# A four-layer graph network on one core: the first layer's square root moved off GpSimd, and the last message stage fed by four row buffers and a broadcast load

## The chip, the cores and the metric

The kernel runs on one core of one Trainium2 chip. The metric is device time in microseconds (us) of one execution; lower is better. The core has five instruction streams that run side by side and meet at semaphores: PE (TensorE, matmuls and transposes), DVE (VectorE), ACT (ScalarE), POOL (GpSimd, which here mostly issues indirect DMAs) and SP (SyncE, which issues plain DMAs).

## The reference

50000 nodes with 128 features, 25000 edges (`src`, `dst`, sorted by `dst`). Four graph layers in a row, each added to its input and normalised:

```python
x = _layernorm(x + _L0_gnn_ref(x, edge_weight, src, dst, ...))      # edge softmax, weighted sum per dst
x = _layernorm(x + _L1_gnn_ref(x, edge_index, ...))                 # the same kind, with W_out and a norm
x = _layernorm(x + _L2_gnn_ref(x, edge_index, ...))                 # three rounds on 50000 nodes + self loops
x = _layernorm(x + _L3_gnn_ref(x, edge_index, edge_attr_64, ...))   # messages, below

# _L3: row = src, col = dst
msg = jnp.concatenate([x[row], x[col], edge_attr], axis=-1)
h = jax.nn.relu(msg @ W1 + b1)
out = jax.ops.segment_sum(h @ W2 + b2, row, num_segments=x.shape[0])
```

The first layer ends, for every node that receives an edge, with `(v - mean) / sqrt(var + 1e-5)`. The last layer adds every edge's message to the row of its source node; sources are random, so the same source can occur several times.

## The kernel before

Edges lie in 25088 slots, 196 (`J`) to each of the 128 partitions; four columns of slots (`ET = 4`, 512 edges) are a group, and there are 49 groups (`EG`). The program is a row of stages, and each engine's stream is written out by hand: `skewed`, `straight` and `groups` unroll or loop over the 49 groups and give each part of a group a lag, so that several groups are in flight. What an engine does next is fixed by that order; what it waits for is a semaphore count (`hold` waits for a count that may be computed in a register).

Two stages are touched.

**The first layer's slot update** (DVE `slot_update(0)`, lines 671 to 740). For each group DVE completes the sums, divides by the softmax sum, adds the row and the bias and takes mean and variance (`aggregate`, lines 676 to 697); then `out0` (lines 703 to 710) scales by the reciprocal root. The root is made on POOL by `root` (line 1784): variance plus epsilon (line 1795), then the power -0.5 (line 1798), four values in each partition. The same POOL stream looks up, for every edge, the row of its source in a table (`look_up`, line 1780: 196 indirect DMAs that fill `gsrc`). Line 1808 alternates them: one root, then four look-ups, 49 times; the root of a group waits for the variance of that group. Ahead of this POOL issues 196 scatters into the table (line 1752), and waits for them (line 1807). Behind it POOL waits for all look-ups (line 1809) and for DVE's stores, and starts to gather rows for the second layer (lines 1824 to 1830), with which the next stage starts on all engines.

**The last message stage** (from POOL's line 1919 to its line 1942). For group g:

- SP loads the rows of the destination side (`load_raw(5)`, line 2068) and the edge attributes (`edge_attr`, line 2125); POOL gathers the source rows (`gather_last`, line 1922, four indirect DMAs at line 1735) into one of two halves of `bufa`, and may do so once PE has turned the group two before.
- DVE spreads each destination's row over its edges (`spread_rows(5)`, lines 840 and 844, one and four dependent operations), then, one group behind (`dedup`, lag 1 at line 1087), copies the four columns of source numbers out over 128 columns (line 1059). PE turns that copy; DVE compares it with the source numbers (line 1065), which gives the matrices `same`: which edges of a group share a source. The last three lines find for each edge whether it is the one that writes, and `idx_add` (line 1084) is where it writes; it waits until the additions of the group two before have landed (line 1083).
- PE turns 16 blocks of 128 columns (`turn_inputs`, lines 1667 to 1670: source rows, destination rows, attributes, source numbers), ACT copies them out of PSUM, PE multiplies by the two weight matrices (`hidden`, `messages`), with ACT in between, and multiplies the messages by `same` (`sums`). ACT copies the sums out (line 1370, seen as line 1105 in the trace).
- POOL adds them to the result in DRAM with four indirect DMAs (line 1939), having waited for ACT, for `idx_add` and for the additions of the group before to land; then it gathers for group g + 3.

PE's order within a step s is `turn_inputs(s)`, `messages(s-1)`, `hidden(s)`, `sums(s-1)`.

## Time and profile before

| | |
|---|---|
| Time, median of three runs | 5124.2 us (5112.9 to 5139.24) |
| The profiled execution | 5110.76 us, its span 5109.0 us |
| Busy over the span | POOL 70%, DVE 65%, PE 49%, ACT 40% |
| Slot update of the first layer | 1513.8 to 1913 us |
| Last message stage | 4132 to 4890 us |

The profile is of one execution. A shares-of-busy figure is an average over stages with different limits, so the two stages are read by themselves: a timeline lists each engine's instructions in order of time with the idle time before them and what ended it, a table of waits sums these, and a table by stage gives the busy time of each engine in a stretch. Line numbers are those of the kernel before.

### The profile page before, as it was taken

What the parts mean: (1) busy time and instruction counts of PE and PEld (TensorE: products, weight loads), DVE (VectorE), ACT (ScalarE), POOL (GpSimd) and SP (SyncE); (2) the same over time, 40 slices, a digit from 0 to 9 for tenths busy, and PEclk for the clock granted to TensorE, in tenths of its full rate; (3) what the DMA queues carried; (4) which work ended last, traced back from release to release, by engine and by line L of the source; (5) the groups of instructions that cost most, each with busy time, mean ns of one, the idle gap of its engine ahead of it and who ended that gap; (6) DMA issues with size and microseconds to landing.
All of it is one profiled execution on the core that took longest, in us unless ns stands there. A gap on an engine that the chain in (4) does not pass through costs nothing. (4 is left out here: it accounts for less than half of the span.)

```text
span 5109.0 us, 66217 instructions
## 1 busy us (share of the span) xinstructions
PE 2524.3 (49%) x14587; PEld 2037.0 (40%) x14587; DVE 3309.6 (65%) x11860; ACT 2046.3 (40%) x4996; POOL 3596.5 (70%) x3719
## 2 busy tenths in 40 slices
PE   2888888888400006641666354551000048888810
PEld 2777777777300005531555343440000035555600
DVE  5888888888486765668666576775444445555444
ACT  2777777777300002321555343442222222222256
POOL 5888888887578887621555676776777767677654
PEclk9999999899755558975655666665555579999855
DMA  2555555555501222210222575554333323333366
GB/s 84 178 187 187 187 187 187 187 187 201 162 20 60 72 69 82 78 42 15 85 87 87 161 234 174 179 181 128 117 109 118 102 67 63 62 62 64 53 196 211
DMA packets 335649, 627.13 MB, mean 123 GB/s; under 512 B 61853, under 2 KB 172870, under 8 KB 335428
## 3 DMA queue, kind: packets, MB, share of 16 engines
q1 hardware_dynamic: 237112, 485.87, 27.7%
q0 software_dynamic: 91296, 113.23, 10.5%
q10 hardware_dynamic: 7020, 25.60, 1.3%
q8 instruction: 76, 1.25, 0.1%
q14 instruction: 145, 1.19, 0.1%
HBM read 279.71 MB, written 348.82 MB: 123 GB/s over the span
## 5 line engine op out<-in xcount | busy, mean ns | idle before, releaser
L1105 ACT ACTIVATE work<-ps 128x512 f32<-128x512 f32 (+4 forms) x968 | 485.2, 536 | 1286.7 <-PE ps L1417 596.8
L1847 POOL DMA_INDIRECT work<-t,gsrc x588 | 645.0, 1097 | 181.2 <-issue 170.0
L1735 POOL DMA_INDIRECT work<-t,gsrc x392 | 402.3, 1026 | 168.4 <-issue 103.8
L1939 POOL DMA_INDIRECT acc<-work,idx_add x196 | 310.4, 1584 | 179.0 <-ACT work L1105 129.2
L1395 PE MATMUL ps<-wext,H 128*128 128x130 f32 x2352 | 380.0, 304 | 0.0
L1395 PEld LDWEIGHTS ps<-wext,H 128*128 128x128 f32 x2352 | 367.9, 219 | 25.0 <-issue 17.6
L1763 POOL TENSOR_TENSOR rs<-rs,half 128x8 f32<-128x8 f32 x196 | 358.2, 1828 | 16.3
L895 DVE TENSOR_TENSOR S<-work,S 128x7 f32<-128x7 f32 x84 | 14.1, 167 | 485.7 <-DMA work<-t,gsrc 485.7
L1882 POOL DMA_INDIRECT acc<-work,dscat x196 | 255.2, 1302 | 70.3 <-issue 70.3
L1622 PE MATMUL ps<-ident,colv 128*1 128x128 f32 x3 | 1.0, 337 | 614.5 <-DVE colv L987 614.5
L1271 ACT ACTIVATE work<-work,B 128x128 f32<-128x128 f32 x588 | 190.2, 391 | 266.5 <-DVE work L939 263.6
L1395 PE MATMUL ps<-H,wext 128*128 128x512 f32 x588 | 279.5, 598 | 9.6 <-ACT H L1105 9.6
L1752 POOL DMA_INDIRECT slot_of_node<-slot_i,dscat x196 | 230.4, 1175 | 62.5 <-issue 62.5
L1735 POOL DMA_INDIRECT work<-in_x,src_i x196 | 228.9, 1168 | 64.1 <-issue 64.1
L1735 POOL DMA_INDIRECT gsrc<-slot_of_node,src_i x196 | 231.6, 1181 | 57.1 <-issue 57.1
L1395 PE MATMUL ps<-wext,work 128*128 128x130 f32 x1180 | 265.5, 383 | 1.5 <-ACT work L1105 1.3
L1236 ACT ACTIVATE work<-ps 128x390 f32<-128x390 f32 (+1 forms) x441 | 182.4, 467 | 207.3 <-DMA t<-work 196.8
L1395 PEld LDWEIGHTS ps<-wext,work 128*128 128x128 f32 x1180 | 249.3, 286 | 27.1 <-ACT work L1105 19.7
L1798 POOL TENSOR_TENSOR rs<-rs,half 128x4 f32<-128x4 f32 (+1 forms) x196 | 242.0, 1235 | 24.9
L1415 PE MATMUL ps<-ident,work 128*128 128x128 f32 x196 | 32.9, 295 | 451.3 <-DMA work<-t,gsrc 421.9
L1735 POOL DMA_INDIRECT work<-in_x,dstc x196 | 212.0, 1081 | 53.3 <-issue 53.3
L1622 PEld LDWEIGHTS ps<-ident,colv 128*1 128x1 f32 x3 | 0.2, 79 | 615.1 <-DVE colv L987 615.1
(329 smaller groups left out, 8942.9 us busy)
## 6 DMA issues: line engine op xcount, KB each, us to landing
t<-work SPq DMA_DIRECT2D x144, 520.0 KB, 5.4
t<-H SPq DMA_DIRECT2D x96, 512.0 KB, 5.0
work<-t SPq DMA_DIRECT2D x84, 455.0 KB
work<-t SPq DMA_DIRECT2D x147, 256.0 KB, 2.9
sums_now<-work SPq DMA_DIRECT2D x84, 448.0 KB, 2.5
t<-work SPq DMA_DIRECT2D x56, 455.0 KB, 3.4
H<-in_x SPq DMA_DIRECT2D x48, 512.0 KB
acc<-H SPq DMA_DIRECT2D x48, 512.0 KB, 5.0
```

Of the source, the lines that this page charges most:

```text
L1105: a.activation(to, of, ACT.Copy).then_inc(sem_, 1)
L1236: a.activation(drow[:, n % 4, 3 * k:3 * k + w, :], PS[2 + k][:, 0:w * EXT].rearrange("p (j e) -> p j e", e=EXT), ACT.Copy, scale=2.0).then ...
L1271: last = a.activation(gate[:, b, r, :], gate[:, b, r, :], ACT.Tanh, scale=l_inv[:, lo + r:lo + r + 1])
L1395: return t.matmul(to, w, m, start=start, stop=stop)
L1415: t.transpose(PS[b][:, i * P:(i + 1) * P], hbuf[:, slot, i, :], ident[:])
L1735: q.indirect_dma_start(out=to, out_offset=None, in_=table, in_offset=bass.IndirectOffsetOnAxis(ap=rows_, axis=0)).then_inc(sem_, 16)
L1752: q.indirect_dma_start(out=slot_of_node[:, :], out_offset=bass.IndirectOffsetOnAxis(ap=dscat[:, j:j + 1], axis=0), in_=slot_i[:, j:j + 1], ...
L1763: c.inc(q.tensor_tensor(root_of, root_of, half[:], ALU.pow))
L1798: c.inc(q.tensor_tensor(rs[:, w, u, 0:n], rs[:, w, u, 0:n], half[:, 0:n], ALU.pow))
L1847: q.indirect_dma_start(out=got[:, n % 3, i, :], out_offset=None, in_=t2[k - 2][:, :], in_offset=bass.IndirectOffsetOnAxis(ap=gsrc[:, lo + ...
L1882: q.indirect_dma_start(out=acc[:, :], out_offset=bass.IndirectOffsetOnAxis(ap=dscat[:, lo + i:lo + i + 1], axis=0), in_=x3o[:, b, i, :], i ...
L1939: q.indirect_dma_start(out=acc[:, :], out_offset=bass.IndirectOffsetOnAxis(ap=idx_add[:, g % 2, i:i + 1], axis=0), in_=bufb[:, g % 2, i, : ...
```

## The change

It has two parts that don't touch each other.

In the first layer's slot update ACT takes the square root of variance plus epsilon (`sqrt0`, a new tile `eps` holds the epsilon), DVE takes its reciprocal at the head of `out0`, and POOL's stream has the 196 look-ups alone.

In the last message stage the source rows of a group go to one of four buffers (`srcs`) in place of two, so POOL gathers four groups ahead and PE's loop is unrolled over four groups. The source numbers are turned once at the start of the program (two more transposes on PE, two more copies on DVE), stored in DRAM as 196 rows of 128 numbers (`src_rows`), and for each group SP loads four of these rows into every partition (`spread_ids`, 2 KB to each partition, 256 KB in all, two buffers `ids`). DVE's copy at line 1059 and PE's four transposes at line 1670 go, and `dedup` follows `spread_rows` of the same group.

```diff
-        srep = bufd[:, ET:2 * ET, :]
+        ids = [bufc[:, 0:ET, :].rearrange("p j q -> p (j q)"), bufd[:, ET:2 * ET, :].rearrange("p j q -> p (j q)")]
+        srcs = [(bufa, bufb)[u // 2][:, u % 2, u // 2 * ET:(u // 2 + 1) * ET, :] for u in range(4)]
...
             dve.wait_ge(s_eset, 1)
+            c.inc(v.tensor_copy(srcT[:, 0, :], PS[2][:, 0:P]))
+            c.inc(v.tensor_copy(srcT[0:J - P, 1, :], PS[2][0:J - P, P:2 * P]))
+            mark["srcT"] = c.n
...
                 def out0(g, b, r, first):
                     c = Chain(dve, s_xo[k])
-                    c.start(g, ET)
-                    hold(dve, s_rc[0], g * 2 + 2)
-                    hold(dve, s_agg[0], g * AGG[0] + AGG[0])
+                    c.start(g, XO[0])
+                    hold(dve, s_rc[0], g + 1)
+                    c.link(v.reciprocal(rs[:, 0, b, 0:ET], rs[:, 0, b, 0:ET]))
...
-                c.inc(v.tensor_copy(srep, sj.unsqueeze(2).broadcast_to([P, ET, P])))
-                mark["srep"] = c.n
-                hold(dve, s_m1, g + 1)
+                hold(dve, s_id[b], r * 16 + 16)
                 if not first:
                     hold(dve, s_mp, g - 1)
                 for j in range(ET):
                     c.inc(v.tensor_scalar(same[:, b, j * (ET + 1):(j + 1) * ET, :].rearrange("p n q -> p (n q)"),
-                                          PS[3][:, j * P:ET * P], src_f[:, bass.ds(back(g) * ET + j, 1)], None,
+                                          ids[b][:, j * P:ET * P], src_f[:, bass.ds(back(g) * ET + j, 1)], None,
                                           ALU.is_equal))
...
-            skewed(dve, [(spread_rows(5), 0), (dedup, 1)])
+            skewed(dve, [(spread_rows(5), 0), (dedup, 0)])
...
-            act.wait_ge(s_agg[0], EG * AGG[0])
+
+            def sqrt0(g, b, r, first):
+                hold(act, s_agg[0], g * AGG[0] + AGG[0])
+                if not first:
+                    hold(act, s_xo[0], g * XO[0] - XO[0])
+                a.activation(rs[:, 0, b, 0:ET], mvs[:, 0, b, 0:ET, 1], ACT.Sqrt, bias=eps[:, 0:1]).then_inc(s_rc[0], 1)
+            groups(act, sqrt0)
...
             t.transpose(PS[0][:, P:2 * P], bufc[:, 1, :], ident[:])
+            t.transpose(PS[2][:, 0:P], src_f[:, 0:P], ident[:])
+            t.transpose(PS[2][0:J - P, P:2 * P], src_f[:, P:J], ident[:])
...
-            def turn_inputs(g, b, r, first):
-                hold(pe, s_ga[5][b], r * 64 + (80 - 16 * b))
+            def turn_inputs(g, slot, r, first):
+                b = slot % 2
+                hold(pe, s_ga[5][slot], r * 64 + 64)
                 hold(pe, s_sp[5], g * (ET + 1) + ET)
-                hold(pe, s_el[b], r * 16 + 16)
-                hold(pe, s_mv, g * MV + mark["srep"])
+                hold(pe, s_el[b], r * 32 + (slot // 2 * 16 + 16))
...
-                    t.transpose(PS[0][:, at], bufa[:, b, i, :], ident[:])
+                    t.transpose(PS[0][:, at], srcs[slot][:, i, :], ident[:])
                     t.transpose(PS[1][:, at], bufa[:, b, ET + i, :], ident[:])
-                    t.transpose(PS[2][0:64, at], eab[:, b, i, :], ident[:])
-                    last = t.transpose(PS[3][:, at], srep[:, i, :], ident[:])
+                    last = t.transpose(PS[2][0:64, at], eab[:, b, i, :], ident[:])
...
-            skewed(pe, [(turn_inputs, 0), (messages, 1), (hidden, 0), (sums, 1)])
+            skewed(pe, [(turn_inputs, 0), (messages, 1), (hidden, 0), (sums, 1)], 4)
...
-            straight([(root(s_agg[0], AGG[0], s_rc[0], 0, ET), 0), (look_up, 0)])
+            straight([(look_up, 0)])
...
-                if g >= 2:
-                    pool.wait_ge(s_m1.sem, g - 1)
+                if g >= 4:
+                    pool.wait_ge(s_m1.sem, g - 3)
...
-            for g in range(3):
+            for g in range(4):
                 gather_last(g)
...
-                if g + 3 < EG:
-                    gather_last(g + 3)
+                if g + 4 < EG:
+                    gather_last(g + 4)
...
+            def spread_ids(g, b, r, first):
+                if not first:
+                    hold(sp, s_mv, g * MV - (2 * MV - mark["same"]))
+                sp.dma_start(ids[b], src_rows[bass.ds(back(g) * ET, ET), :].rearrange("j p -> (j p)").unsqueeze(0).broadcast_to(
+                    [P, ET * P])).then_inc(s_id[b], 16)
             sp.wait_ge(s_xout, 64)
-            skewed(sp, [(load_raw(5, t3), 0), (edge_attr, 0)])
+            sp.wait_ge(s_srows, 32)
+            skewed(sp, [(load_raw(5, t3), 0), (spread_ids, 0), (edge_attr, 0)])
```

How the instructions stand in a row shows both parts. First POOL between the scatters into the table and the gathers of the second layer; `slot_of_node` is the table, `rs` and `mvs` the root and the statistics of a group. Before, it begins:

```order
L1767 TENSOR_TENSOR nmr<-nmr,rs 128x8
L1752 DMA slot_of_node<-slot_i,dscat 50176x1 x147
L1795 TENSOR_SCALAR rs<-mvs 128x4
L1798 TENSOR_TENSOR rs<-rs,half 128x4
L1735 DMA gsrc<-slot_of_node,src_i 128x1 x4
L1795 TENSOR_SCALAR rs<-mvs 128x4
L1798 TENSOR_TENSOR rs<-rs,half 128x4
L1735 DMA gsrc<-slot_of_node,src_i 128x1 x4
```

and goes on so for 49 groups. The same place of POOL's stream in the changed program:

```order
L1781 TENSOR_TENSOR nmr<-nmr,rs 128x8
L1766 DMA slot_of_node<-slot_i,dscat 50176x1 x147
L1749 DMA gsrc<-slot_of_node,src_i 128x1 x196
L1749 DMA work<-t,gdst 128x128
L1749 DMA work<-t,gsrc 128x128 x196
```

The 196 look-ups stand behind the scatters without a wait for DVE, and the gathers of the second layer follow them.

Then DVE at the start of the last message stage; `endm` and `cont` belong to `spread_rows`, everything with `H`, `cnt`, `idf` to `dedup`. Before:

```order
L840 TENSOR_TENSOR work<-work,endm 128x4x128
L844 SCALAR_TENSOR_TENSOR work<-work,cont 128x128 x3
L840 TENSOR_TENSOR work<-work,endm 128x4x128
L844 SCALAR_TENSOR_TENSOR work<-work,cont 128x128 x4
L1059 COPY work<-src_f 128x512
L1065 TENSOR_SCALAR H<-ps,src_f 128x512
L1065 TENSOR_SCALAR H<-ps,src_f 128x384
L1065 TENSOR_SCALAR H<-ps,src_f 128x256
L1065 TENSOR_SCALAR H<-ps,src_f 128x128
L1070 TENSOR_TENSOR work<-H,tri 128x512
```

The same place of DVE's stream in the changed program:

```order
L849 TENSOR_TENSOR work<-work,endm 128x4x128
L853 SCALAR_TENSOR_TENSOR work<-work,cont 128x128 x3
L1072 TENSOR_SCALAR H<-work,src_f 128x512
L1072 TENSOR_SCALAR H<-work,src_f 128x384
L1072 TENSOR_SCALAR H<-work,src_f 128x256
L1072 TENSOR_SCALAR H<-work,src_f 128x128
L1077 TENSOR_TENSOR work<-H,tri 128x512
```

The copy is gone, the compare reads SBUF (`work`) in place of PSUM (`ps`), and group 0's `dedup` stands ahead of group 1's `spread_rows`.

## Rows read from the trace of the kernel before

**Rows 1.** By stage: length; busy PE, weight loads, DVE, ACT, POOL; PE clock, DMA share, GB/s.

```profile
1554.00:1913.00 359.00, 0.00 (x0) 0.00 (x0) 260.83 (x901) 0.00 (x0) 293.96 (x293) 0.50 0.23 71
4132.00:4890.00 758.00, 636.84 (x3185) 422.36 (x3185) 389.67 (x1049) 196.85 (x343) 506.45 (x395) 0.92 0.35 62
```

**Rows 2.** Timeline of the slot update: start, us, engine, line, [idle before <-releaser].

```profile
1704.62 1.29 POOL L1735 DMA_INDIRECT gsrc<-slot_of_node,src_i  x1 [0.30 <-issue]
...
1707.74 1.12 DVE L583 TENSOR_SCALAR work<-work,mvs,rs 128x128 f32<-128x128 f32 x4 [1.19 <-POOL rs L1798]
```

**Rows 3.** Groups of instructions, 1556 to 1905: count, busy, mean ns, idle before.

```profile
L1735 POOL DMA_INDIRECT gsrc<-slot_of_node,src_i x191 | 226.4, 1185 | 55.8 <-issue 55.8
```

**Rows 4.** Timeline, the first and the last instructions of the slot update.

```profile
1513.81 1.14 DVE L682 SCALAR_TENSOR_TENSOR H<-Cf,firstm,H 128x128 f32<-128x128 f32 x4
...
1553.11 0.23 POOL L1795 TENSOR_SCALAR rs<-mvs 128x4 f32<-128x4 f32 x1 [1.23 <-DMA slot_of_node<-slot_i,dscat]
...
1909.68 0.94 POOL L1735 DMA_INDIRECT gsrc<-slot_of_node,src_i  x1 [0.30 <-issue]
1913.39 0.94 POOL L1735 DMA_INDIRECT work<-t,gdst  x1 [2.77 <-DMA gsrc<-slot_of_node,src_i]
```

**Rows 5.** DVE's smallest reciprocal: count, min/median/max ns, first and last start.

```profile
L947 DVE RECIPROCAL B<-B x84: 192/195/198, 2866.0 to 4087.5; 128x7 f32<-128x7 f32 x84
```

**Rows 6.** The additions of the last message stage, in the same form.

```profile
L1939 POOL DMA_INDIRECT acc<-work,idx_add x196: 1538/1563/2017, 4170.8 to 4880.1; - x196
```

**Rows 7.** Timeline of the last message stage, one pair of groups.

```profile
4437.53 1.61 POOL L1939 DMA_INDIRECT acc<-work,idx_add  x1 [4.73 <-ACT work L1105]
...
4446.70 0.16 DVE L1084 TENSOR_TENSOR idx_add<-idf,spare 128x4 int32<-128x4 f32 x1 [1.87 <-DMA acc<-work,idx_add]
...
4449.05 0.95 POOL L1735 DMA_INDIRECT work<-t,gsrc  x1 [0.30 <-issue]
...
4450.32 1.61 POOL L1939 DMA_INDIRECT acc<-work,idx_add  x1 [0.32 <-ACT work L1105]
4450.39 0.35 DVE L844 SCALAR_TENSOR_TENSOR work<-work,cont 128x128 f32<-128x128 f32 x1 [0.20 <-DVE work L844]
4450.96 0.69 DVE L1059 COPY work<-src_f 128x512 f32 x1 [0.22 <-DVE work L844]
...
4452.47 0.30 PE L1667 MATMUL ps<-ident,work 128*128 128x128 f32 x1 [3.25 <-DVE work L1059]
...
4465.96 1.61 POOL L1939 DMA_INDIRECT acc<-work,idx_add  x1 [2.99 <-ACT work L1105]
```

**Rows 8.** Who waited for whom, 4200 to 4850: us in total, times, longest.

```profile
PE ps L1667 <- DVE work L1059: 55.1, 25, 3.7
...
PE ps L1667 <- DMA work<-t,gsrc: 23.6, 7, 4.3
```

**Rows 9.** Issue to landing, 4200 to 4850: gathers (L1735), additions (L1939), loads of rows.

```profile
DMA to landing us min/median/max: 2.4/2.5/3.1
...
DMA to landing us min/median/max: 3.2/3.4/4.8
...
work<-t SPq DMA_DIRECT2D x42, 256.0 KB, 3.2
```

**Rows 10.** Timeline of PE: transposes at full and at half rate.

```profile
4422.91 0.27 PE L1669 MATMUL ps<-ident,work 128*64 128x128 f32 x1
4423.02 0.27 PE L1670 MATMUL ps<-ident,work 128*128 128x128 f32 x1
...
4423.92 0.42 PE L1667 MATMUL ps<-ident,work 128*128 128x128 f32 x1
4424.14 0.42 PE L1668 MATMUL ps<-ident,work 128*128 128x128 f32 x1
```

**Rows 11.** Timeline: DVE's copy beside an idle POOL, and PE's turn behind it.

```profile
4436.02 0.43 DVE L1059 COPY work<-src_f 128x512 f32 x1 [0.17 <-DVE work L844]
...
4436.79 0.30 PE L1667 MATMUL ps<-ident,work 128*128 128x128 f32 x1 [0.36 <-DVE work L1059]
```

More of the change, by code:

```diff
@@ L176, in build @@
         one = sb("one", [P, 1])
+        eps = sb("eps", [P, 1])
         tri = sb("tri", [P, P])
@@ L204, in build @@
         crossm = sb("crossm", [P, J])
+        srcT = sb("srcT", [P, 2, P])
         xi = sb("xi", [P, 3], i32)
@@ L350, in build @@
         s_ga = {k: [From(s_rows_in[b], k * (EG // 4 + (b == 0)) * 128) for b in range(4)] for k in (0, 1)}
-        s_ga[5] = two("s_gathered5_")
+        s_ga[5] = [From(s_rows_in[b], (EG // 4 + (b == 0)) * 192) for b in range(4)]
         s_ga0 = s_rows_in
@@ L426, in build @@
         s_el = two("s_edge_attr_loaded")
+        s_srows = sem("s_src_rows_stored")
+        s_id = two("s_src_rows_spread")
         s_ma = sem("s_message_act")
@@ L438, in build @@
         s_fr = sem("s_final_rstd")
-        MV = 1 + ET + 11
+        MV = ET + 11
         AGG = [4 + 1 + 2 + 2 * ET, ET + 1]
-        XO = [ET, 1]
+        XO = [ET + 1, 1]
         Z1 = 2 + 2 * ET
@@ L462, in _ @@
             c = Chain(dve, s_vset)
-            for t, val in ((half, -0.5), (zero, 0.0), (one, 1.0)):
+            for t, val in ((half, -0.5), (zero, 0.0), (one, 1.0), (eps, LN_EPS)):
                 c.inc(v.memset(t[:], val))
@@ L835, in body @@
                     if start:
-                        hold(dve, *((s_gd, 16) if k == 1 else (s_ga[5][0], 80)))
+                        dve.wait_ge(s_gd, 16 if k == 1 else 32)
                     if not first:
@@ L1702, in sums @@
                     for j in range(i + 1):
-                        last = mm(PS[7][:, i * D:(i + 1) * D], same[:, b, j * ET + i, :], bufd[:, j, :],
+                        last = mm(PS[7][:, i * D:(i + 1) * D], same[:, b % 2, j * ET + i, :], bufd[:, j, :],
                                   start=j == 0, stop=j == i)
                 last.then_inc(s_mp, 1)
-            skewed(pe, [(turn_inputs, 0), (messages, 1), (hidden, 0), (sums, 1)])
+            skewed(pe, [(turn_inputs, 0), (messages, 1), (hidden, 0), (sums, 1)], 4)
         @block.gpsimd
@@ L1922, in gather_last @@
             def gather_last(g):
-                if g >= 2:
-                    pool.wait_ge(s_m1.sem, g - 1)
-                if g == 0:
-                    fetch(bufa[:, 0, 2 * ET - 1, :], t3[:, :], gdst[:, J - 1:J], s_ga[5][0])
+                if g >= 4:
+                    pool.wait_ge(s_m1.sem, g - 3)
                 for i in range(ET):
                     j = back(g) * ET + i
-                    fetch(bufa[:, g % 2, i, :], t3[:, :], gsrc[:, j:j + 1], s_ga[5][g % 2])
-            for g in range(3):
+                    fetch(srcs[g % 4][:, i, :], t3[:, :], gsrc[:, j:j + 1], s_ga[5][g % 4].sem)
+            fetch(bufa[:, 0, 2 * ET - 1, :], t3[:, :], gdst[:, J - 1:J], s_gd)
+            for g in range(4):
                 gather_last(g)
@@ L1981, in _ @@
             sp.dma_start(slot_of_node.rearrange("(p c) w -> p (c w)", p=P), node_i[:]).then_inc(s_slots, 16)
+            sp.wait_ge(s_vset, mark["srcT"])
+            sp.dma_start(src_rows[0:P, :], srcT[:, 0, :]).then_inc(s_srows, 16)
+            sp.dma_start(src_rows[P:J, :], srcT[0:J - P, 1, :]).then_inc(s_srows, 16)
             for i in range(ET):
@@ L2140, in _ @@
             all_of(s_el, 16)
+            all_of(s_id, 16)
 def kernel(**inputs):
```

3 lines of the change are left out of this document (2 added, 1 removed).

## The prediction

> **What bounds the kernel now.** The table by stage comes first. In the slot update of the first layer PE and ACT do nothing, DVE is busy 261 of 359 us and POOL 294 [rows 1]. In the last message stage PE is busy 637 of 758 us and POOL 506 [rows 1]; neither is full, so a chain through several engines sets the pace, and it has to be read from a timeline.
>
> *Slot update.* POOL has no wait there but its own issue gaps, while DVE stands still before each group's scaling, 1.19 us, until POOL's power is out [rows 2]. POOL is the bound. The stage ends when POOL starts on the second layer's rows at 1913.39, 2.77 us behind its last look-up, which waits only for that look-up to land [rows 4]. DVE could begin at 1513.81, but POOL first finishes its scatters, at 1553.11 [rows 4].
>
> *Last message stage.* The additions run from 4170.8 to 4880.1 [rows 6]. The last group's four take three starts of about 1.85 us, so 48 group periods last 4874.6 - 4170.8 = 703.8 us: 14.66 each, 29.3 for two. The timeline shows why two groups belong together: additions of group g start at 4437.53; `idx_add` of g + 2 waits for them to land, until 4446.70; then DVE spreads rows until 4450.74, copies the source numbers until 4451.65, PE starts to turn at 4452.47, and after its products and ACT's copy the additions of g + 2 start at 4465.96 [rows 7]. That ring has 28.43 us for two groups. The group between fits into its gaps: its additions start at 4450.32, 0.32 us behind the last gather [rows 7]. Something else ends at the same point as the copy: the last gather of that batch was issued at 4449.05 [rows 7], and gathers land 2.4 to 3.1 us after issue [rows 9], at 4451.5 to 4452.1. That explains why PE starts 0.8 us behind a copy which elsewhere it follows in 0.34 [rows 11], and why the table of waits names the copy 25 times and a gather 7 times before the same transpose [rows 8]. Both waits must go for the ring to shrink; the change takes both.
>
> **The change part by part.**
>
> *Root off POOL.* POOL keeps 196 look-ups. Each takes 1.185 us on average with DVE at work beside it, and 55.8/191 = 0.29 between two [rows 3]: 1.477 us, so 289.5 us for all. They begin at 1553.1 in place of the first root and end at 1842.6; the first gather of the next stage then follows 2.8 us later, at 1845. That is 68 us ahead of 1913.4. Bounds: with 0.94 and 0.30, the last look-up beside an idle DVE [rows 4], all end at 1796; with 1.29 and 0.30, the longest kind [rows 2], at 1865, a gain of 45. I take the mean, because it already was measured in the stretch in which DVE ran: POOL's roots, during which DVE waited, held no look-up.
>
> DVE must not become the bound in its place. Its group lasts about 7.27 us now, 1.19 of it the wait [rows 2], leaving 6.1; the reciprocal adds 0.195 [rows 5] and some 0.15 of semaphore, so 6.45 us, times 49 is 316. It starts at 1513.81 [rows 4], freed of the scatters too, and ends at 1830, with its last store (a 256 KB load takes 3.2 [rows 9]; a store I take as the same) at 1833. This is 10 us before POOL's look-ups and caps the gain at 80 even where look-ups are quick. ACT's root for a group runs while DVE works on the next and hides there; ACT, idle in this stage, has nothing queued behind it but its own wait for the same stores. The next stage is set by POOL's gathers and moves as a block. Part A: 68, between 45 and 80.
>
> *Four row buffers and the broadcast load.* In the ring, the step from the end of the spreading (4450.74) to PE's start (4452.47) is 1.73 us [rows 7]. With rows gathered a group earlier and no copy, 0.34 to 0.45 remains [rows 11]: 1.3 us saved. PE's turn has 12 transposes in place of 16; they stand 0.11 us apart at the full clock, 0.22 where it is granted half [rows 10]: 0.44 to 0.88, I take 0.6. DVE's wait on `idx_add`, POOL's 9.2 us from additions to landing and PE's products stay. So 1.9 us for two groups, over 24 pairs 46 us. The pair becomes 27.4. POOL alone needs 12.8 for a group (4437.53 to 4450.32) [rows 7], 25.6 for two, so it is not yet the bound, but it is what stands next: it caps the saving at 3.7 us a pair, 89 in all. PE's first turn no longer stands behind group 1's spreading, which saves another 2 us at the start of the stage. `dedup` without lag waits for `same` inputs that were loaded a pair earlier and for sums that PE has finished by then; it delays nothing on the ring, as DVE would wait for the landing anyway. If that cover went, it would be 2 us of compares a group.
>
> The broadcast load is new: 256 KB a group, no such row here. The nearest is the load of 256 KB, 3.2 us [rows 9], against a pair of 27 us in which it may land; SP is otherwise idle. DMA engines are busy 0.35 at 62 GB/s [rows 1]; 256 KB every 13.7 us is 19 GB/s more, in proportion to bytes 0.11. Below, it costs nothing; above, it moves each awaited landing from 3.4 to the 4.8 of the longest [rows 9], 1.4 us a pair, 34 in all. I take nothing, since it is issued just after the spreading, when no landing is awaited. Part B: 48, between 14 and 90.
>
> *Setup.* Two transposes and two small copies ahead of the first edge fetch: 2 x 0.22 [rows 10] and 2 x 0.3, so 1 us lost; two small stores on SP, waited for by nobody.
>
> Sum: 68 + 48 - 1 = 115 us. From the profiled execution's 5110.8 that gives 4996; that execution was 13 us below the median of the three, 5124.2, from which the forecast is taken: 5009.
>
> **A rule weighed.** DVE's copy takes 0.43 us beside an idle POOL [rows 11] and 0.69 beside POOL's additions [rows 7]; so the two engines get in each other's way. The Trainium skill (GPSIMD Engine Reference, section Specifications) says that GpSimd shares its SBUF interfaces with VectorE, with contention for instructions in a two-port mode or with two SBUF inputs. By that rule the four compares, which now read SBUF, would join those that hold POOL up; that is the third rival.
>
> **Rivals.**
>
> 1. *Look-ups at their slowest.* DVE no longer pauses, so every look-up meets it: 1.59 us each, part A 45, 5032. For it: 1.29 beside DVE's two-input adds [rows 2] against 0.94 alone. Against: the mean already holds this mix. Chance 0.12.
> 2. *PE stays at full clock.* The pair of rows 7 ran wholly at 0.11 us a transpose and took 28.4, where the mean pair takes 29.3. PE's idle time before a turn falls from 3.25 us [rows 7] to about 2, and if the clock then never drops, another 0.9 us a pair goes: 22 us, 4987. Chance 0.13.
> 3. *The compares hold POOL up.* They last 1.4 to 1.9 us a group; where they lie over the additions of the ring, POOL's issues stretch by as much, by an estimate from these two 1.2 us a pair, 29 in all: part B falls to 19, 5038. For: the copy's 0.43 and 0.69. Against: the compares start with PE's turn, some 13 us behind the ring's additions. Chance 0.10.
> 4. *Slower: the broadcast load lands late.* Its buffers are two, so a group can't be shorter than half of the time from one compare through the load to the next. To take back the whole 115 us, 2.3 us a group over the old 14.66, a load with its compare would have to take 34 us, ten times the 3.2 us of a load of that size [rows 9]; from 27 us on it would begin to bind. At 42 us, groups of 21, the kernel would be at 5360. Nothing here reads one DRAM row for all partitions at such a rate, so it can't be excluded. Chance 0.03.
> 5. *The second part does nothing*, because the ring closes by a wait that the trace hides (the raw rows on SP's queue, now behind the new load): part B zero, 5057. Chance 0.05.
>
> **How the numbers follow.** The forecast, 5009, has 0.52. Rivals 1, 3 and 5 reach 5057, rival 2 goes down to 4987 and both parts at their upper middle to 4975. Leaving out rival 4 and the ends, 4976 to 5056 holds 8 in 10. A measurement of this kernel can tell about 0.5%, 26 us, from no change: faster means under 5098. The forecast and rivals 1, 2, 3 and 5 all lie there, 0.92 together; 0.05 is left for several of the losses at once, down to within 26 us, and 0.03 for rival 4. Faster 0.92, same 0.05, slower 0.03.
>
> **What would show it.** Step A: POOL's look-ups start at about 1554 whatever DVE does, take 1.48 us from one to the next, and the gathers of the second layer start near 1845, with DVE done 10 us before. If DVE's last store is what POOL waits for, DVE's group was mis-sized. Step B: from the first to the last addition about 658 us in place of 704 (pairs of 27.4), no wait of PE for a gather, a gap of 0.35 to 0.5 us between the spreading and PE's turn, POOL's gaps before the additions down from 4.7 and 0.3 us. Wrong would be: look-ups of 1.3 us and more; additions stretched beside the compares; a wait of DVE for the broadcast load; pairs that stay at 29.

## The result, and the profile after

| | before | after |
|---|---|---|
| Time, median | 5129.02 us (5112.9 to 5139.24) | 4994.58 us (4977.78 to 4998.07) |
| Ratio | | 0.9742 [0.9712, 0.9772] |
| The profiled execution | 5110.76 us | 4977.78 us |

The kernel is 134 us faster; 4995 lies inside the range of 4976 to 5056, 14 us below the forecast of 5009. (The forecast was counted from a median of 5124 for before; the four executions here give 5129.) The two profiled executions differ by 133 us, and these can be laid out by four marks. The first fetch of the second layer comes at 1836.8 in place of 1913.4: 76.6 us. Between that and the first fetch of the last stage nothing was changed, and 6.0 us went. From there to the first addition 38.5 became 32.6: 5.9 us. From the first to the last addition 709.3 became 664.8: 44.5 us. Behind the last addition nothing moved. 76.6 + 6.0 + 5.9 + 44.5 = 133.0.

The table by stage of the changed kernel, with the columns of [rows 1]:

```profile
1554.00:1836.80 282.80, 0.00 (x0) 0.00 (x0) 234.43 (x845) 12.48 (x42) 217.62 (x197) 0.50 0.26 81
4049.70:4745.00 695.30, 609.18 (x2989) 396.54 (x2989) 333.05 (x979) 196.72 (x343) 503.64 (x391) 0.94 0.44 83
```

POOL's busy time in the slot update fell from 294 to 218 us; ACT's roots cost 12.5 us in an engine that had nothing to do. In the last stage DMA share and traffic rose, 0.35 and 62 GB/s to 0.44 and 83, which is for the most part the broadcast load, and PE's clock went from 0.92 to 0.94.

**Slot update.** Counts, min/median/max ns, first and last start of the look-ups and of the last stage's additions:

```profile
L1749 POOL DMA_INDIRECT gsrc<-slot_of_node,src_i x196: 940/1063/1426, 1554.4 to 1834.1; - x196
...
L1952 POOL DMA_INDIRECT acc<-work,idx_add x196: 1538/1553/2047, 4082.3 to 4747.1; - x196
```

The timeline of one group in the middle (columns as in [rows 2]), and of the end of the stage:

```profile
1636.19 1.11 DVE L592 TENSOR_SCALAR work<-work,mvs,rs 128x128 f32<-128x128 f32 x4 [0.18 <-DVE rs L716]
...
1637.32 1.07 POOL L1749 DMA_INDIRECT gsrc<-slot_of_node,src_i  x1 [0.30 <-issue]
1638.53 0.69 DVE L697 TENSOR_TENSOR work<-H,B 128x512 f32 x1 [0.18 <-DVE H L691]
1638.69 1.35 POOL L1749 DMA_INDIRECT gsrc<-slot_of_node,src_i  x1 [0.30 <-issue]
1639.33 0.69 DVE L703 TENSOR_TENSOR work<-work 128x512 f32<-128x512 f32 x1
1640.13 0.69 DVE L704 TENSOR_TENSOR work<-work,bias_bc 128x512 f32<-128x512 f32 x1
1640.35 1.28 POOL L1749 DMA_INDIRECT gsrc<-slot_of_node,src_i  x1 [0.30 <-issue]
...
1641.90 0.38 DVE L588 BATCH_NORM_AGGREGATE mvs<-st 128x2 f32<-128x6 f32 x4
1641.94 0.94 POOL L1749 DMA_INDIRECT gsrc<-slot_of_node,src_i  x1 [0.30 <-issue]
1642.19 0.14 DVE L716 RECIPROCAL rs<-rs 128x4 f32<-128x4 f32 x1
1642.49 0.30 ACT L1266 ACTIVATE rs<-mvs,eps 128x4 f32<-128x4 f32 x1 [6.03 <-DVE rs L716]
1642.72 1.12 DVE L592 TENSOR_SCALAR work<-work,mvs,rs 128x128 f32<-128x128 f32 x4 [0.38 <-DVE rs L716]
...
1823.09 1.11 DVE L592 TENSOR_SCALAR work<-work,mvs,rs 128x128 f32<-128x128 f32 x4
...
1834.07 0.94 POOL L1749 DMA_INDIRECT gsrc<-slot_of_node,src_i  x1 [0.30 <-issue]
1836.76 0.94 POOL L1749 DMA_INDIRECT work<-t,gdst  x1 [1.75 <-DMA gsrc<-slot_of_node,src_i]
```

POOL waits for no other engine; its one longer pause, 3.91 us before 1719.39, has nothing in the trace that ends it, and before had one of 3.07. DVE's pause before the scaling is 0.18 to 0.38 us in place of 1.19; its group takes 6.5 us (1636.19 to 1642.72). ACT's root of the group takes 0.30 us, the reciprocal 0.14. DVE is done at 1824.2, 10.8 us before the last look-up ends, so POOL still ends the stage. Look-ups come (1834.1 - 1554.4) / 195 = 1.434 us apart. In this group one that lies beside DVE's three 128x512 operations with two inputs (a product and two adds, "the adds" below) takes 1.28 to 1.35, one beside its statistics 0.94.

**Last stage.** 48 group periods last 4741.6 - 4082.3 (the last group's first addition lies 5.5 us before its last): 13.73 each, 27.5 a pair. One pair:

```profile
4348.74 1.64 POOL L1952 DMA_INDIRECT acc<-work,idx_add  x1 [3.11 <-ACT work L1112]
...
4357.86 0.16 DVE L1091 TENSOR_TENSOR idx_add<-idf,spare 128x4 int32<-128x4 f32 x1 [4.67 <-DMA acc<-work,idx_add]
...
4361.34 1.61 POOL L1952 DMA_INDIRECT acc<-work,idx_add  x1 [0.30 <-issue]
4361.50 0.35 DVE L853 SCALAR_TENSOR_TENSOR work<-work,cont 128x128 f32<-128x128 f32 x1 [0.20 <-DVE work L853]
...
4362.24 1.31 DVE L1072 TENSOR_SCALAR H<-work,src_f 128x512 f32<-128x512 f32 x4 [0.39 <-DVE work L853]
4362.41 0.45 PE L1682 MATMUL ps<-ident,work 128*128 128x128 f32 x1 [3.00 <-DVE work L853]
...
4376.76 1.64 POOL L1952 DMA_INDIRECT acc<-work,idx_add  x1 [3.04 <-ACT work L1112]
```

It is the ring of [rows 7] with its middle cut out: additions at 4348.74, landing and `idx_add` at 4357.86, spreading until 4361.85, PE 0.56 behind it where 1.73 stood before, additions at 4376.76. The group between starts 0.30 behind the last gather as before. Yet this pair takes 28.02 us, against 28.43 in [rows 7]: 1.27 less up to PE's start and 0.86 more from there to the additions. The granted clock was another in that second part, 1.00 in before and 0.89 in the changed kernel (columns as in [rows 1]):

```profile
4452.50:4466.00 13.50, 12.85 (x70) 8.50 (x71) 7.80 (x21) 4.02 (x7) 8.68 (x8) 1.00 0.40 68
4362.40:4376.80 14.40, 14.39 (x73) 10.07 (x74) 7.55 (x23) 4.01 (x7) 9.23 (x9) 0.89 0.49 101
```

The waits, 4120 to 4710 (columns as in [rows 8]):

```profile
DVE idx_add L1091 <- DMA acc<-work,idx_add: 156.9, 42, 4.7
...
PE ps L1682 <- DVE work L853: 58.0, 22, 3.2
POOL acc L1952 <- ACT work L1112: 57.1, 23, 4.3
```

PE waits for no gather and DVE for no broadcast load. What PE waits for is the spreading, which waits for `idx_add`, which waits for the additions of the group two before. That is the wait to aim at next.

### The profile page after: what moved, and what is told of

It is laid out like the page before. It is cut to its first block and busy times, and to the rows that moved or that the text cites. A ratio compares the mean times of both kernels' runs of the same rounds, so it can differ in the third digit from the quotient of the medians.

```text
span 4976.0 us, 66063 instructions
## 1 busy us (share of the span) xinstructions
PE 2489.9 (50%) x14393; PEld 2005.0 (40%) x14393; DVE 3259.0 (65%) x11863; ACT 2060.8 (41%) x5047; POOL 3507.5 (70%) x3621
## 5 line engine op out<-in xcount | busy, mean ns | idle before, releaser
L1861 POOL DMA_INDIRECT work<-t,gsrc x588 | 625.3, 1063 | 181.2 <-issue 167.3
L1749 POOL DMA_INDIRECT work<-t,gsrc x392 | 404.0, 1031 | 172.4 <-issue 109.3
L1749 POOL DMA_INDIRECT gsrc<-slot_of_node,src_i x196 | 217.6, 1110 | 64.5 <-issue 63.0
L757 DVE BATCH_NORM_STATS2 st<-H 128x6 f32<-128x128 f32 x1176 | 241.8, 279 | 5.0
L1618 PE MATMUL ps<-ident,H 128*128 128x128 f32 x392 | 95.1, 417 | 282.7 <-DVE H L978 282.7
```

What stands on the lines that cost most here:

```text
L757: last = v.bn_stats(st[:, which, i, :], src_of(i))
L1749: q.indirect_dma_start(out=to, out_offset=None, in_=table, in_offset=bass.IndirectOffsetOnAxis(ap=rows_, axis=0)).then_inc(sem_, 16)
L1861: q.indirect_dma_start(out=got[:, n % 3, i, :], out_offset=None, in_=t2[k - 2][:, :], in_offset=bass.IndirectOffsetOnAxis(ap=gsrc[:, lo + ...
```

## Experiments

Saved time below is by ratios, times 5126 us; an interval of 0.003 is 15 us. "Additions" is the time from the first to the last addition in the one profiled execution.

| kernel | median us | ratio to before | additions | 2nd layer's first fetch |
|---|---|---|---|---|
| first part alone | 5031.1 | 0.9818 [0.9798, 0.9838] | 728.6 | 1826.4 |
| second part alone | 5054.1 | 0.9861 [0.9844, 0.9878] | 658.1 | 1900.0 |
| changed, idle roots on POOL | 5052.1 | 0.9859 [0.9834, 0.9884] | 664.7 | 1903.3 |
| changed, again | 4987.8 | 0.9732 [0.9714, 0.9751] | 672.9 | 1839.4 |
| changed, third time | 4989.4 | 0.9744 [0.9699, 0.9789] | 671.3 | 1837.2 |
| four row buffers, copy kept | 5015.4 | 0.9784 [0.9755, 0.9814] | 679.5 | 1839.4 |
| broadcast load, gathers as before | 5025.9 | 0.9785 [0.9753, 0.9817] | 695.2 | 1839.8 |
| changed, load twice | 4998.3 | 0.9733 [0.9708, 0.9758] | 664.5 | 1841.3 |
| changed, four `idx_add` | 4941.5 | 0.9635 [0.9608, 0.9661] | 615.1 | 1841.3 |
| before, four `idx_add` | 5140.8 | 1.0047 [1.0020, 1.0074] | 746.7 | 1914.6 |
| before, longer DVE loop | 5156.0 | 1.0065 [1.0043, 1.0087] | 761.7 | 1904.5 |
| changed, two adds left out | 4959.1 | 0.9698 [0.9643, 0.9754] | 668.0 | 1812.7 |

The median of before moved between 5113 and 5136 from chip to chip, so ratios are compared, not times.

### Each part alone

The edits are the hunks of the change on `sqrt0`, `out0` and POOL's `straight` line for the one, all others for the other. First part alone:

> The kernel before with the first part alone: root on ACT and DVE, POOL's look-ups alone; the last message stage as before. Theory (POOL's own work sets the end of the slot update): the gathers of the second layer start 75 to 78 us earlier than 1913.4, the last message stage keeps its 709 us from the first to the last addition, and the time falls by 68 to 80 us (ratio 0.984 to 0.987). Rival (the rounds in the middle gain too, because something in the first part reaches them): the first gather of the last message stage moves by over 85 us, and the time falls by over 85 us. Rival (the next stage gives back 10 us, as in the profile of the changed kernel, where the second large reciprocal came only 67 us earlier): the time falls by 58 to 66 us.

Second part alone:

> The changed kernel with the first part undone: only the four row buffers and the broadcast load. Theory (the ring of two groups, 29.3 us before and 27.4 after): 704 us for 48 groups become 655 to 665, and the first addition comes 5 to 6 us sooner behind the first gather; the time falls by 47 to 55 us (ratio 0.989 to 0.991). If the two parts help each other, their gains alone sum to less than the 134 us of the whole: then this one and the other run give together under 115.

The changed kernel beside them:

> The changed kernel once more, beside the others. Theory: ratio to the kernel before 0.972 to 0.976. In this profile the stage of the second layer and the three rounds show whether the 10 us lost in the one and the 17 us gained in the other, in the first profile of it, belong to the change (then both are here again, within 2 us) or to one execution (then they differ by 5 us and more).

The first part alone saves 93 us, the second 71; together they save 137, not more than the sum but 27 less, by the intervals give or take some 17. Both single runs saved more than their theories had (68 to 80, and 47 to 55). For the first, the numbers of its first rival came (over 85 us, and the last stage's first gather 86.5 us earlier) but not its reason: the rounds took 1222 us, as in before, and the slot update itself had gained 87.0. For the second, the additions were as expected, but the first of them came 2.6 us sooner behind the first gather, not 5 to 6.

The traces don't show the 27. Both profiled executions are the slowest of their kernel, and against the one of before they save 67.8 and 48.2 us, 116 together, where the changed kernel's saves 133. In the slot update alone the single runs gain more than the whole (87.0 and 13.4 against 76.6). With the second part alone the slot update, whose code there is untouched, ended 13 us earlier than in before, measured from the first fetch; its look-ups took 1.09 us on average for 1.18, though they lay beside DVE's adds as long as in before. And with the first part alone look-ups came 1.36 us apart, so that the fetch came at 1826.4, held by DVE's last store and not by a look-up:

```profile
1822.48 1.11 DVE L584 TENSOR_SCALAR work<-work,mvs,rs 128x128 f32<-128x128 f32 x4
...
1826.42 0.94 POOL L1742 DMA_INDIRECT work<-t,gdst  x1 [3.25 <-DMA t<-work]
```

So what the slot update gains depends by some 10 us on how POOL's and DVE's instructions happen to meet. The last stage goes the other way: with the first part alone, where its code is that of before, it took 728.6 us for 709.3. From 4278 on each pair there lasts about 30.7 us, PE's first transpose takes 0.45 us in all of them and the granted clock is 0.89, where the stage had 0.94 in before. The pairs of before that start so, the last four for example, last as long. That clock, and not the code, is what the two traces of this stage differ by.

The second trace of the changed kernel was to tell whether the second layer's stage, 11 us longer in the first trace than in before, and the rounds, 17 us shorter, belong to the change. They were 7 longer and 11 shorter in the second trace, level and 7 shorter in the third. Neither size belongs to the change.

### Is it POOL's time, or who computes the root?

The changed kernel, with the two small instructions put back between the look-ups. They read nothing of DVE and nobody reads them.

```diff
-            straight([(look_up, 0)])
+            def idle_root(g, b, r, first):
+                idle.sync()
+                idle.link(q.tensor_scalar(idle_in[:, b, :], half[:, 0:ET], 2.0, None, ALU.add))
+                idle.inc(q.tensor_tensor(idle_out[:, b, :], idle_in[:, b, :], half[:, 0:ET], ALU.pow))
+            straight([(idle_root, 0), (look_up, 0)])
```

> The changed kernel, but POOL again does an addition and a power of 128x4 between each four look-ups, on tiles that nobody reads: it waits for nothing but itself, and DVE's roots still come from ACT. Theory (POOL's instructions are the cost, not DVE's wait for them): 49 x 1.4 = 68 us come back, look-ups end near 1904 and the time is 60 to 70 us above the changed kernel's. Rival (the cost before was that DVE stood waiting for POOL and POOL for DVE): under 20 us come back.

The timeline:

```profile
1665.72 0.26 POOL L1829 TENSOR_SCALAR idle_in<-half 128x4 f32<-128x4 f32 x1
1666.06 1.04 POOL L1830 TENSOR_TENSOR idle_out<-idle_in,half 128x4 f32<-128x4 f32 x1
1667.30 1.16 POOL L1752 DMA_INDIRECT gsrc<-slot_of_node,src_i  x1 [0.20 <-issue]
...
1903.27 0.94 POOL L1752 DMA_INDIRECT work<-t,gdst  x1 [1.68 <-DMA gsrc<-slot_of_node,src_i]
```

The fetch falls back from 1839.4 to 1903.3 and the time rises by 64 us over the changed kernel on the same chip. That is 64 of the 77 us of the first part, 1.3 a group: it was POOL's own time for the two instructions (1.45 us together on average), not a wait between engines.

### The two halves of the second part

Both start from the changed kernel. The first keeps the copy, its four transposes, `dedup`'s lag and no broadcast load; the second keeps the broadcast load but lets POOL gather as if there were two buffers.

```diff
-                hold(dve, s_id[b], r * 16 + 16)
+                c.inc(v.tensor_copy(srep, sj.unsqueeze(2).broadcast_to([P, ET, P])))
+                mark["srep"] = c.n
+                hold(dve, s_m1, g + 1)
...
-            skewed(dve, [(spread_rows(5), 0), (dedup, 0)])
+            skewed(dve, [(spread_rows(5), 0), (dedup, 1)])
```

```diff
-                if g >= 4:
-                    pool.wait_ge(s_m1.sem, g - 3)
+                if g >= 2:
+                    pool.wait_ge(s_m1.sem, g - 1)
...
-                if g + 4 < EG:
-                    gather_last(g + 4)
+                if g + 3 < EG:
+                    gather_last(g + 3)
```

> The changed kernel with only half of the second part: four row buffers, but DVE's copy of the source numbers, PE's four transposes of it and the lag of one group are kept, and there is no broadcast load. Theory (the ring closes through the copy, and through the gather when the copy is not there): without the copy's removal the ring saves only what PE waited longer than the copy asked for, about 0.4 us a pair, so first to last addition about 690 to 710 us where the changed kernel has 665 to 673, and the time is 30 to 45 us above the changed kernel, about 5025. Rival (the buffers alone do it): first to last addition within 10 us of the changed kernel's, time within 12 us of it.

> The changed kernel with the other half of the second part: broadcast load, no copy, no lag, but the gathers wait as if there were two row buffers (three groups ahead, and not before PE has turned the group two before). Theory: the ring then closes through the gather's landing, which was nearly as late as the copy; the shorter turn (12 transposes in place of 16) and some 0.5 us remain as gain, about 1 us a pair: first to last addition 680 to 690 us, time 15 to 30 us above the changed kernel. Rival (the copy alone was the cost): first to last addition within 6 us of the changed kernel's, time within 8 us, and PE waits for no gather.

The waits of the kernel with four buffers and the copy, 4140 to 4700:

```profile
DVE H L1075 <- PE ps L1689: 108.0, 39, 4.2
...
PE ps L1686 <- DVE work L1069: 60.1, 35, 3.2
```

and of the one with the load and the old gathers:

```profile
DVE idx_add L1091 <- DMA acc<-work,idx_add: 159.3, 38, 4.9
...
PE ps L1682 <- DMA work<-t,gsrc: 77.2, 21, 4.1
```

Each half alone leaves PE at the wait that the other half would have removed: the copy in the first, a gather in the second. By the ratios each saves 17 us on top of the first part (0.9818 to 0.9784 and 0.9785), and both together 44 (to 0.9732). That 17 + 17 is less than 44 fits two waits that end at nearly the same point, but with 15 us on each number it isn't shown. What is shown is that the load and the missing copy alone are not the whole: 695.2 us of additions (5 more than expected) against 665 to 673, and PE waits for gathers. For the buffers alone it is less firm: the time by ratio lies 27 us above the changed kernel, but the additions, 679.5, lie only 7 to 15 us above its three traces, and the rival had allowed 10. They are also shorter than the 690 to 710 expected: the size was off there. The copy took over 0.5 us in 11 of 49 groups, in before in 17, and PE's clock was 0.97, against 0.93 to 0.94 in the changed kernel's traces and 0.90 with the first part alone; how much of the 679.5 is due to the clock was not separated.

### What the broadcast load costs

```diff
-                sp.dma_start(ids[b], src_rows[bass.ds(back(g) * ET, ET), :].rearrange("j p -> (j p)").unsqueeze(0).broadcast_to(
-                    [P, ET * P])).then_inc(s_id[b], 16)
+                for to in (ids[b], Hflat[:, 12288 + b * ET * P:12288 + (b + 1) * ET * P]):
+                    sp.dma_start(to, src_rows[bass.ds(back(g) * ET, ET), :].rearrange("j p -> (j p)").unsqueeze(0).broadcast_to(
+                        [P, ET * P])).then_inc(s_id[b], 16)
```

> The changed kernel with the broadcast load issued twice for each group (the second to memory that nothing reads), so 512 KB a group. Theory (the load is hidden; landings of the additions don't get later by it): within 8 us of the changed kernel, first to last addition 660 to 675 us. Rival (the load's traffic makes each awaited landing later): as much again as it already costs, up to 1.4 us a pair, 34 us, slower.

By stage, 4120 to 4680:

```profile
4120.00:4680.00 560.00, 499.82 (x2478) 327.60 (x2476) 277.53 (x812) 162.67 (x285) 418.73 (x324) 0.95 0.53 104
```

The second load raises DMA share from 0.45 to 0.53 and traffic from 85 to 104 GB/s in this stretch, and moves nothing that the intervals can tell: ratio 0.9733 against 0.9732 and 0.9744, additions 664.5 against 664.8 to 672.9. A second load costs nothing, which speaks for taking nothing for the first.

### The next wait: four buffers for `idx_add`

```diff
-        idx_add = sb("idx_add", [P, 2, ET], i32)
+        idx_add = sb("idx_add", [P, 4, ET], i32)
...
-                if not first:
-                    hold(dve, s_add, g * 64 - 64)
-                c.link(v.tensor_tensor(idx_add[:, b, :], idf[:], spare[:], ALU.add))
+                if not (isinstance(g, int) and g < 4):
+                    hold(dve, s_add, g * 64 - 192)
+                c.link(v.tensor_tensor(idx_add[:, slot, :], idf[:], spare[:], ALU.add))
```

DVE's loop is written out over four groups for it. On the changed kernel:

> The changed kernel with idx_add in four buffers in place of two, so that DVE waits for the additions of the group four before, not two before. Nothing else changes. Theory (the ring of two groups is closed by the landing of the additions of the group two before; behind it stands POOL, whose additions and gathers of one group take 12.7 us): the group period falls from 13.7 to about 12.8 us, first to last addition 610 to 630 us, time 35 to 55 us below the changed kernel, about 4945, and DVE waits for additions almost never. Rival (another wait, PE's stream or ACT, closes the ring right behind it): less than 12 us below the changed kernel.

The waits, 4120 to 4680:

```profile
DVE H L1072 <- PE ps L1415: 147.5, 43, 4.5
...
POOL acc L1959 <- issue: 53.4, 175, 0.3
POOL work L1756 <- issue: 47.8, 157, 0.3
PE ps L1689 <- DMA work<-t,gsrc: 31.2, 29, 1.6
...
DVE idx_add L1091 <- DMA acc<-work,idx_add: 8.8, 34, 0.3
```

4941.5 us, ratio 0.9635: about 50 us under the changed kernel, as the theory had it. The long wait is gone (0.3 us is what remains of it), groups come every 12.6 to 13.5 us without a pattern of two, PE's clock is 1.00, and POOL's idle time is the 0.3 us between its instructions. POOL is now the bound of this stage. This is the fastest kernel of the study.

On the kernel before, the same edit:

> The kernel before with idx_add in four buffers in place of two, nothing else. Theory (with two row buffers and the copy, the ring of two groups is closed at the same point by the gather of the group three behind as by the landing of the additions, so taking away one of the waits alone gives little): first to last addition 690 to 709 us (before 709), time 0 to 15 us below before; PE's turn then waits for gathers more than the 7 times of before. Rival (the landing of the additions alone closes the ring, and the same edit is worth about 50 us here too): time 40 us or more below before.

It was slower by 0.5%, with 746.7 us of additions, and no expectation held that. The timeline showed why: at the head of every fourth group, where DVE's loop returns, DVE stood 6 us on nothing that the trace names. A last run took that apart: before, with its loop written out over four groups and nothing else.

```diff
-            skewed(dve, [(spread_rows(5), 0), (dedup, 1)])
+            spread5 = spread_rows(5)
+
+            def spread_of(g, slot, r, first):
+                spread5(g, slot % 2, r * 2 + slot // 2, isinstance(g, int) and g < 2)
+
+            def dedup_of(g, slot, r, first):
+                dedup(g, slot % 2, r * 2 + slot // 2, isinstance(g, int) and g < 2, slot)
+            skewed(dve, [(spread_of, 0), (dedup_of, 1)], 4)
```

> The kernel before with DVE's loop of the last message stage written out over four groups in place of two; idx_add keeps its two buffers and its wait, so only the loop's form changes. The run with four buffers on the kernel before stood 6.0 to 6.4 us at the head of every fourth group, where the loop returns, on nothing that the trace names. Theory (the longer loop itself costs this): the same gap at line 840 once in four groups here, partly beside the wait for the landing: time 10 to 45 us above before. Rival (the gap belongs to the buffers, a wait that the trace doesn't name): no gap over 1 us with no releaser, time within 8 us of before.

The timeline there:

```profile
4359.02 0.16 DVE L1084 TENSOR_TENSOR idx_add<-idf,spare 128x4 int32<-128x4 f32 x1 [2.12 <-DMA acc<-work,idx_add]
...
4364.95 0.69 DVE L840 TENSOR_TENSOR work<-work,endm 128x512 f32<-128x512 f32 x1 [5.76 <-issue]
```

The gap is there, and the time is 0.65% up, 33 us. The longer loop costs it, not the buffers. Against this kernel the four buffers on before are worth 1.0065 - 1.0047, about 9 us, within the 0 to 15 of the theory and far from 50, though 9 us is less than the intervals can tell from nothing. It fits that taking away the landing wait pays only once copy and gather no longer end at the same point; but the gap of 6 us stands in both of these runs and may hide a gain, so that isn't shown.

### What stretches a look-up

The changed kernel without two of the three adds (the node's own row and the bias):

```diff
-                        c.link(v.tensor_tensor(to, to, bufa[:, b, 0:ET, :], ALU.add))
-                        c.inc(v.tensor_tensor(to, to, bc(bias_bc[:], ET), ALU.add))
```

> The changed kernel without two of the first layer's three two-input adds for each group (the node's own row and the bias are not added, so the output differs): DVE's group falls by 1.6 us, from 6.35 to about 4.75. Theory (look-ups are stretched where they lie beside DVE's two-input adds and hardly beside its other work; three adds of 2.1 us cost 0.8 us of look-ups a group): while DVE works a look-up comes every 1.30 to 1.34 us in place of 1.43, then every 1.25; the second layer's first fetch comes about 25 us earlier than in the changed kernel, near 1812, and the time is 25 us lower. Rival (any work of DVE stretches look-ups alike): 1.42 to 1.45 us while DVE works, the fetch near 1823 or later, 13 us lower or less.

Its look-ups from 1560 to 1740, while DVE works:

```profile
L1747 POOL DMA_INDIRECT gsrc<-slot_of_node,src_i x136: 940/945/1358, 1559.0 to 1739.8; - x136
```

and those of the changed kernel:

```profile
L1749 POOL DMA_INDIRECT gsrc<-slot_of_node,src_i x124: 940/1067/1364, 1560.3 to 1738.9; - x124
```

136 against 124 in the same stretch: 1.34 us apart, not 1.45. The fetch came at 1812.7, where the theory had put it near 1812, and the time was 30 us under the changed kernel on that chip. But the pitch alone doesn't decide it, for with the first part alone, all adds in place, the same stretch has 133, 1.36 us apart:

```profile
L1742 POOL DMA_INDIRECT gsrc<-slot_of_node,src_i x133: 940/947/1362, 1559.7 to 1739.8; - x133
```

Look-up by look-up the timelines say more. In every trace each look-up over 1.2 us beside DVE lies beside one of the adds, and none that touches no add is that long (0 of 104 in the changed kernel): DVE's other work doesn't do this. But to lie there is not enough. Of the look-ups with more than 0.3 us beside adds, 89 of 93 were over 1.2 us in before and 80 of 82 in the changed kernel, but 35 of 82 with the first part alone and 46 of 93 with the second part alone. What else decides was not found. The Trainium skill (GPSIMD Engine Reference, section Specifications) says that GpSimd shares its SBUF interfaces with VectorE, with contention for VectorE's instructions with two SBUF inputs or in a two-port mode. The traces agree for those with two inputs as far as this goes, with 1.28 to 1.35 us against 0.94 where they do contend.

The third run of the changed kernel:

> The changed kernel once more, beside the two others and before on one chip: a ratio to before of 0.971 to 0.976, first to last addition 658 to 675 us, the look-ups 1.43 us apart. A ratio outside of this would say that the differences of 10 us between the earlier experiments are not to be read.

All three of its bounds held.

## Why the prediction was right, and where it was off

- **POOL bounds the slot update.** Right. The idle roots bring 64 us back.
- **Part A, 68 us, between 45 and 80.** Measured 77.7 (76.6, and 1.1 later start). The mechanism was right; the term that was mis-sized is the look-up's pitch: 1.477 us taken, 1.434 measured, 8.4 us over 196 look-ups. I had taken the mean of before "because it already was measured in the stretch in which DVE ran". A look-up took 1.11 us on average where 1.185 was taken; the gaps went the other way, 0.32 for 0.29. That overlooked which part of DVE's group it ran beside, but only a part of the difference comes from there. Before, POOL's root lay over DVE's statistics, and 93 look-ups lay more than 0.3 us beside adds; now 82 do, the statistics have look-ups beside them, at 0.94, and so have the ten microseconds after DVE's end. Beside the same kind of work look-ups were shorter too, 1.31 for 1.34 beside adds and 0.97 for 1.04 away from them, and why is open.
- **DVE done 10 us before, group of 6.45 us.** It was done 10.8 us before the last look-up's end, with groups of 6.3 to 6.5. The cap, DVE's last store, decided in the run of the first part alone: there the fetch came 87 us earlier, above the 80 named as a cap, since DVE was done at 1823.6 and not at 1830.
- **Part B, 48 us.** Measured 50.4: 44.5 for 46 in the ring, 5.9 for 2 ahead of it; the two other traces of the changed kernel give 43.5 and 45.5 in all against the same trace of before. Pairs of 27.5 for 27.4. (The prediction's 704 and 658 us are 48 group periods, measured 703.8 and 659.3; from the first to the last addition it is 5.5 more.) The step from 1.73 us to 0.4 was nearly right, 0.56 in the pair shown. The term of 0.6 us for four transposes fewer was not borne out there: 12 transposes at 0.21 us take longer than 16 at the 0.11 of the pair in [rows 7], and the pair gave 0.86 us back behind PE's start. How often the clock falls, the prediction did not work out; by it the traces with the whole second part range from 658 us of additions at 0.96 to 673 at 0.93, so that the mean pair came within 0.1 us of 27.4 is in part luck. POOL's gaps before the additions went from 4.73 and 0.32 to 3.11 and 0.30 in the pairs shown. After a wait of 3 us PE's first transposes took 0.42 to 0.45 us in many pairs, the form in which [rows 10] shows half rate, and pairs came in steps of 26.7, 28.0 and 29.2.
- **No gather wait, no wait for the load.** Right in the trace, and a second load cost nothing.
- **"Both waits must go for the ring to shrink."** Wrong as strictly as it was put. Each half alone brought about 17 of the 44 us by the ratios, and with the buffers alone the additions took 679.5 us, where the same stage of before took 709.3 and 728.6 in two traces. The step that failed is the reading that copy and gather end at one point in every pair, taken from one pair [rows 7]; over the whole stage each is the later one some of the time, as the 25 and 7 waits of [rows 8] say.
- **Setup, 1 us lost.** The last scatter starts 1.1 us later, at 1552.0 for 1550.9.
- **Rivals.** Look-ups at their slowest: no. PE at full clock: no, 0.94. The compares hold POOL up: no; additions took 1.58 us on average before and after, and compares from SBUF were shorter than from PSUM (1.3 us for four beside an earlier 1.93 where the copy was kept). Load late, part B nothing: no.
- **What the sum missed.** 133 against 115: 9.7 in part A, 2.4 in part B, and 6.0 in stages that no one touched. Unchanged code varied by as much as 27 us between traces (the rounds of the third layer, from the first to the last gather, lasted 1205 to 1232 us in the fourteen traces), so 6 us there have no cause to be looked for.

## What to carry to other kernels

A small instruction on an engine that only issues DMAs costs about its full length (here 1.3 us a group for two that take 1.45), and it should move to an engine that is idle in that stage. When two waits end within a microsecond of each other, removing one can look like nothing or like half, and removing both exposes the next: look it up in the table of waits after the change and go on, here for another 50 us. When a duration is carried over from a stretch, ask which of the other engine's instructions it lay beside, not only whether the other engine was busy. And before two timelines of a stage are compared, compare the granted clock of TensorE in them.

## What the runs showed of the hardware that was not expected

**A loop that is too long is loaded again on each turn.** In before, DVE's loop over two groups returns without a gap. Written out over four groups it stood 5.6 to 6.3 us at each return. The table of DMA queues, 400 us in the middle of the last stage (packets, MB, share of 16 engines), first of before:

```profile
q14 instruction: 2, 0.02, 0.0%
```

then of before with the longer loop:

```profile
q14 instruction: 32, 0.26, 0.2%
```

and of the changed kernel with four `idx_add`, whose loop is also written out over four groups but has neither the copy, nor the waits that belong to it, nor the lag:

```profile
q14 instruction: 3, 0.02, 0.0%
```

Three of the 32 packets of before with the longer loop move between 4296 and 4302, where DVE stands in one of its gaps until 4301.20:

```profile
q14 instruction: 3, 0.02, 1.5%
```

Instructions are fetched anew on the turns of that loop and not in the other two kernels, so it is likely that the two bodies lie on either side of a limit. The Trainium skill (Runtime: NRT & Kernel Launch, section Instruction fetch mechanics) says that a taken branch to a page that is no longer held makes the sequencer fetch it before going on. These traces agree, and put about 6 us on it. Where exactly the limit lies was not tried.

**Two engines that never wait for each other still set each other's pace.** The same 196 look-ups beside the same DVE work came 1.36 us apart with the first part alone and 1.43 to 1.44 in the seven traces of the changed kernel and of those that differ from it only in the last stage, and nothing in the code of that stage differs. The share of the look-ups beside adds that are stretched differs (35 of 82 against 80 of 82). Something like it shows also where the two engines do wait for each other: with the second part alone the slot update, untouched, ended 13 us sooner than in before. What picks the pattern was not found.
